# Folding Wv and Wd into W2 with unsplit fp32 products instead of three fp32r products

### Which function is being tuned?

```python
qn, kvn = layer_norm(x, g_q, be_q), layer_norm(ctx, g_kv, be_kv)
q = qn @ Wq.T + bq                # Wq 512x512
k = kvn @ Wk.T + bk               # Wk 512x384
v = kvn @ Wv.T + bv               # Wv 512x384
attn = softmax(q @ k.T)           # 224x750 per sequence
out = x + (attn @ v) @ Wd.T + bd  # Wd 512x512
```

### What does the change do?

TensorE multiplies the fp32 chunks of `wvd` as they were loaded, in the same place of its list: 12 products in place of 36. The four hi and four lo parts of Wv and of Wd are no longer made by ScalarE, VectorE and GpSimd. The two buffers for them are gone, and z_hi1 and the rows, which lay over them, have memory of their own.

```diff
@@ fold on TensorE
-                def part(l, r, start, done):
-                    for k in range(KC):
-                        last = nc.tensor.matmul(ps[:, W2_BANK0 + k, :], l[:, e, k * P:(k + 1) * P], r[:, e, KD:],
-                                                start=start, stop=done)
-                        if done:
-                            last.then_inc(w2_filled, 1)
-
-                pe.wait_ge(wv_hi_ready, e + 1)
-                pe.wait_ge(*wd_hi_of(e))
-                part(wvd_hi, wvd_hi, e == 0, False)
-                pe.wait_ge(wd_split, e + 1)
-                part(wvd_hi, wvd_lo, False, False)
-                pe.wait_ge(wv_split, e + 1)
-                part(wvd_lo, wvd_hi, False, e == EC - 1)
+                pe.wait_ge(wvd_loaded[e], 16)
+                for k in range(KC):
+                    last = nc.tensor.matmul(ps[:, W2_BANK0 + k, :], wvd[:, e, k * P:(k + 1) * P], wvd[:, e, KD:],
+                                            start=e == 0, stop=e == EC - 1)
+                    if e == EC - 1:
+                        last.then_inc(w2_filled, 1)
@@ ScalarE
-            hi_wv(0)
-            hi_wv(1)
             hi_wk(0)
-            hi_wv(2)
-            hi_wd(2)
-            hi_wv(3)
-            hi_wd(3)
             hi_wq(0)
@@ VectorE
-            hi_wd(0)
-            lo_wd(0)
-            hi_wd(1)
-            lo_wd(1)
             dve.wait_ge(k_rows_ready, 1)
...
-            lo_wd(2)
             dot_wk(1)
-            lo_wd(3)
             lo_wk(1)
@@ GpSimd
-            lo_wv(0)
-            lo_wv(1)
-            lo_wv(2)
             pool.wait_ge(vecs_loaded, 16)
             split_ck(0)
-            lo_wv(3)
             lo_wq(0)
```

More of the change, by code:

```diff
@@ L125, in program @@
         wvd = sb("wvd", [P, EC, KD + E])
+        z_hi = [sb("z_hi0", [P, MT, KD], F32R)]
         with ExitStack() as once:
[L127 to L132, removed]
+            xw = sb("xw", [P, QC, NB], on=once)
+        z_hi.append(sb("z_hi1", [P, MT, KD], F32R))
+        rows = [sb(f"rows{b}", [NR, M]) for b in range(PB)]
         pt = []
@@ L174, in program @@
         const_ready = sem("const_ready")
[L175 to L178, removed]
         w2_filled = sem("w2_filled")
@@ L269, in row_place @@
             return ps[0:NR, bank, at:at + (j1 - j0) * P]
-        def wd_hi_of(e):
-            return (wd_hi_dve, e + 1) if e < WD_DVE else (wd_hi_act, e - WD_DVE + 1)
         def rt_split_of(b, k):
@@ L286, in c_bank @@
             return ps[:, C_BANKS[b][k], 0:2 * N]
-        WD_DVE = 2
         XT_DVE = 2
@@ L573, in _ @@
         def _(act):
[L574 to L579, removed]
             def normalise_x(b):
@@ L749, in lo @@
                 nc.vector.tensor_tensor(into, source, hi.bitcast(F32), ALU.subtract).then_inc(done, 1)
[L751 to L757, removed]
             def scale_wk(e):
@@ L1014, in wk_bq @@
                                                ALU.mult)
[L1016 to L1019, removed]
             def lo_wq(e):
```

### Where does the old version spend its time?

One profiled execution on the slowest core, in us unless ns is written; L12 is line 12 of the kernel. 1 busy time (PEld: TensorE's weight loads), 2 busy tenths in 40 slices (PEclk: granted clock), 3 DMA queues, 4 the chain that ended last, 5 costly groups with the idle time before them and its releaser, 6 DMA issues.

```text
span 89.1 us, 1224 instructions; the slowest of 8 cores (87.3 to 89.1 us)
## 1 busy us (share of the span) xinstructions
PE 71.4 (80%) x395; PEld 63.0 (71%) x395; DVE 69.8 (78%) x156; ACT 49.8 (56%) x87; POOL 54.4 (61%) x60
## 2 busy tenths in 40 slices
PE   3949958998495998999999991394964999969980
PEld 3937627797584976899998890393953999769970
DVE  0037998996999699999966902999999999999560
ACT  5062249328966799494932899796682883220000
POOL 3008169998499999999899206699966039500000
PEclk9999999999999999999999999999999569999999
DMA  0979999999999999956700000000000000000342
GB/s 6 196 239 309 274 255 226 285 229 314 418 332 312 292 323 285 315 139 159 264 11 0 0 0 0 0 0 0 0 0 0 0 7 0 0 0 0 135 186 91
DMA packets 3574, 12.49 MB, mean 140 GB/s; under 512 B 528, under 2 KB 1168, under 8 KB 2928
## 3 DMA queue, kind: packets, MB, share of 16 engines
q1 hardware_dynamic: 3568, 12.41, 47.2%
HBM read 11.50 MB, written 0.92 MB: 139 GB/s over the span
## 4 chain that ended last, share of the span: by engine, by line
DVE 30%; PE 18%; DMA 16%; POOL 13%; ACT 9%; SPq 6%; issue 6%; POOLq 0%
DMA wq<-in_wq 16%; DVE prob L871 7%; PE ps L342 4%; ACT z L650 4%; DVE c_lo L749 4%; PE ps L344 4%; POOL z_rstd L1050 4%; PE ps L343 4%; PE ps L486 3%; DVE xt_lo L749 3%; POOL xw L1102 3%; POOL wq_lo L1023 2%; DVE a_lo L749 2%; DVE c_hi L894 2%; POOL rt_lo L1057 2%
## 5 line engine op out<-in xcount | busy, mean ns | idle before, releaser
L1063 POOL TENSOR_TENSOR z_lo<-z,z_hi 128x768 fp32r<-128x768 f32 x6 | 12.7, 2132 | 6.1 <-ACT z_hi L659 6.1
L502 PE MATMUL ps<-pt,z_hi 128*128 128x448 f32 x30 | 11.0, 405 | 0.0
L499 PE MATMUL ps<-pt,z_lo 128*128 128x224 f32 x36 | 9.5, 293 | 1.2 <-POOL z_lo L1063 1.2
L1018 POOL TENSOR_TENSOR wvd_lo<-wvd,wvd_hi 128x384 fp32r<-128x384 f32 x4 | 4.6, 1150 | 8.0 <-ACT wvd_hi L579 8.0
L499 PEld LDWEIGHTS ps<-pt,z_lo 128*128 128x128 f32 x36 | 7.7, 214 | 1.9 <-issue 1.2
L342 PE MATMUL ps<-rt_lo,g_hi 128*112 128x376 f32 x24 | 8.3, 347 | 0.1
L343 PE MATMUL ps<-rt_hi,g_lo 128*112 128x376 f32 x24 | 8.0, 334 | 0.0
L344 PE MATMUL ps<-rt_hi,g_hi 128*112 128x376 f32 x24 | 8.0, 334 | 0.0
L342 PE MATMUL ps<-wk_lo,wq_hi 128*128 128x386 f32 x16 | 5.6, 348 | 2.5 <-POOL wk_lo L1035 2.5
L486 PE MATMUL ps<-ident,prob 112*128 112x112 f32 x24 | 3.1, 276 | 5.5 <-DVE prob L871 5.5
L1068 POOL TENSOR_TENSOR w_lo<-w,w_hi 128x512 fp32r<-128x512 f32 x3 | 4.1, 1395 | 4.5 <-ACT w_hi L602 4.5
(11 more groups left out here) (118 smaller groups left out, 231.9 us busy)
## 6 DMA issues: line engine op xcount, KB each, us to landing
z<-in_ctx SPq DMA_DIRECT2D x2, 1152.0 KB, 20.7
raw_t<-in_ctx_cols SPq DMA_DIRECT2D x2, 1126.5 KB, 23.3
wvd<-in_wvd SPq DMA_DIRECT2D x4, 448.0 KB, 7.4
wq<-in_wq SPq DMA_DIRECT2D x4, 256.0 KB, 13.0
wd_rows<-in_wd_rows SPq DMA_DIRECT2D x1, 1024.0 KB, 22.1
x<-in_x SPq DMA_DIRECT2D x2, 448.0 KB, 13.8
x_cols<-in_x_cols SPq DMA_DIRECT2D x1, 896.0 KB, 5.3
wk<-in_wk SPq DMA_DIRECT2D x2, 384.0 KB, 10.2
```

The source lines that it names most:

```text
L499: last = nc.tensor.matmul(c_bank(b, k)[:, 0:N], z_lo[b][:, j, cols], pt[b][:, j, 0, :], start=False, stop=False)
L502: last = nc.tensor.matmul(c_bank(b, k), z_hi[b][:, j, cols], hi_lo, start=False, stop=j == MT - 1)
L1063: nc.gpsimd.tensor_tensor(z_lo[b][:, js, :], z[b][:, js, :], z_hi[b][:, js, :].bitcast(F32), ALU.subtract).then_inc(z_split[b], 1)
```

### What were the times without the change?

| what | us |
|---|---|
| time, median of 3 runs (lowest to highest) | 92.74 (92.72 to 92.97) |
| the profiled execution's own time | 90.92 |
| its span, slowest core (all cores) | 89.1 (87.3 to 89.1) |
| PE busy (TensorE matmul) | 71.4 (80%) |
| DVE busy (VectorE) | 69.8 (78%) |
| POOL busy (GpSimd) | 54.4 (61%) |
| ACT busy (ScalarE) | 49.8 (56%) |

### Faster or slower?

New time over old: 1.0176, so slower.

The changed kernel takes 93.04 us (median of 20 runs, 92.35 to 94.19), the kernel before 92.74 us (20 runs, 90.68 to 93.75). The ratio of the runs that count as undisturbed is 1.0176, with a 95% interval of 1.0111 to 1.0242: slower. The runs behind this ratio are those in which the two dies agree, and they may agree at a high or at a low TensorE clock. The medians of all runs differ by 0.3% only. That clock is what the change moves.

A forecast was written before the change was run, and what follows sets the result against it. The prediction took loads, not an engine, to bound the kernel where the change acts; the removed work lay ahead of 20.30 us, so the path sum was 0. It forecast 92.6 us, range 91.9 to 93.4 us.

The forecast's parts named there:

- That the path is bound by the loads up to 20 us: Chain of waits lies 13.94 us on loading wq chunk 2; ScalarE, idle 2.00 us, takes it at 20.30 us.
- 9.5 us of lo parts: Work removed ahead of 20.30 us: 4.9 us of VectorE and 4.6 us of GpSimd, claimed worth 0 on the path.
- What an unsplit product costs: In the fold from 6.0 us: twelve products may cost 1.1 us each unseen; 0.86 us estimated from four passes.
- Behind that point no instruction is taken away or moved. So the sum on the path is 0.: Behind 20.30 us, where ScalarE takes wq chunk 2, the instructions stay as they were; claimed effect on the path 0.
- rival for slower, a longer fold: At 1.35 us per product, fold ends 22.2 us, fold_a(2) starts 3 us late, kernel 94.7 us; slower overall: chance 0.22.

### Why was the prediction right and wrong?

**That the path is bound by the loads up to 20 us: right.** The prediction said that the work taken from the other engines lies ahead of a point where all of them wait for the third chunk of wq (the loaded Wq), and is worth nothing. At an equal clock a core takes 87.45 us with the change and 87.7 us without it, and 90.2 against 90.3 us at the lower clock. The prediction named 9.5 us of lo parts only; with the hi parts the three engines lost 14.2 us of busy time, and that was worth no more than the 0.25 us. In the first profiles ScalarE took up the chunk about 1 us earlier with the change (19.50 against 20.46 us, mean of eight cores). That was no gain of the change: another profile of the kernel before has it at 19.85 us, another of the changed one at 19.72 us.

**What an unsplit product costs: right.** The prediction gave twelve products up to 1.1 us each before they would delay anything, and an estimate of 0.86 us. They took 0.86 us at the full clock and 1.06 us (two steps of 0.53 us) at 0.81, and the fold was over at 17.7 us, as before.

**The step that failed: "Behind that point no instruction is taken away or moved. So the sum on the path is 0."** The list of instructions is unchanged there, but not the speed of TensorE. The prediction had no term for TensorE's clock, and so put the cost of a change of clock at nothing. The trace that it read could not warn of it: all cores of that execution had a mean clock of 0.957 or more, and it took 90.92 us where the median was 92.74 us. In the profiled execution of the changed kernel the clock of all eight cores fell to 0.81 of full speed at about 11 us, inside the fold, and was not full again in the remaining 78 us. Its rival for slower, a longer fold, named the wrong mechanism. That the measured 93.04 us is near the 92.6 us forecast is luck: the forecast knew nothing of the low clock, which the kernel before mostly has on some core as well.

**The main cause.** Unsplit fp32 products in the fold put more cores at a lowered TensorE clock. The two cores of a neighbouring pair always agree, so pairs are counted, and "low" means a mean granted clock under 0.90: 86 of 104 pairs (83%) were low with the change, 43 of 112 (38%) without it. A core at the lowered clock takes about 2.7 us more (90.2 against 87.45 us). Within one execution of a kernel in which TensorE multiplies unsplit but all hi and lo parts are still made, a low core took 90.7 us and a high one 87.0 us with the same program; the low one lost 1.5 us between 36 and 50 us, in the products for G and the scores, 0.7 us in the softmax and the context, and 1.1 us in the hidden product (8.88 against 7.75 us).

**What makes it fall.** The operands of the fold's products decide. With a tile of zeros in the place of Wv, which leaves W2 zero, and otherwise the instructions, the memory and the relief of the changed kernel, the time fell to 92.10 us and only 5 of 24 pairs were low. Those five had a mean clock of 0.86 to 0.87. In the traces a pair with such a mean (0.870 and 0.882) fell near 33 us, and every pair that fell in the fold, near 11 us, has 0.81 to 0.82. So by this mark no pair of 24 fell in the fold, against 84 of 104 with the change and 39 of 112 before it. Neither the relief of the other engines nor a TensorE without pauses is enough by itself, as the run with zeros had both.

Two more runs bear on the form of the product. With the unsplit products alone, and all hi and lo parts still made, 14 of 20 pairs were low. With four fp32r passes of the rounded copies back to back for each product 19 of 48 were low, as many as before the change. That speaks for the unsplit form itself. But the passes waited for their hi parts: from 6 to 10 us TensorE was busy for 3.1 us there and for 3.8 us in the changed kernel. How much of the share is the form and how much the denser start, with ordinary operands, is not settled.

A limit on what the array draws would do all this, but current was not measured: that the unsplit form draws more is argued from the counts. The Trainium skill ("TensorE: Matmul & The Clock Gate", Part 1) describes such a peak-current limiter, with a clock of 13/16, 0.8125, once three cores of a die run dense matmuls, and says that zeros don't trip it. The 0.81 and the run with zeros agree. Its statement that the whole die falls does not agree with the runs here: in 59 of 154 cases one pair of a die was low and the other not. Nor do the runs fit a fall whenever all cores are busy: 69 of 112 pairs of the kernel before kept the high clock.

**Why 2.7 us on a core is only 0.3 to 0.4 us on the kernel.** The slowest core sets the time, and 25 of 28 executions of the kernel before had a low pair already. Only the few without one were about 1 us faster (91.59 us). In the executions counted the change takes these away and adds low pairs to the rest: 93.04 against 92.63 us in the median. Such a difference of medians alone would show nothing: two sets of executions of the unchanged kernel, side by side, had 92.24 and 92.57 us. The counts of pairs show it. The ratio of 1.0176 (1.0111 to 1.0242) leaves about 91.4 us for the kernel before (93.0 / 1.0176), the level of its executions without a low pair, against executions of the changed kernel in which mostly all four pairs were low (10 of 12). That reading is argued: the clocks of the executions of the kernel before in that ratio are not on record.

**Open.** No trace shows where the clock falls in the kernel before; that it is mostly near the fold is an estimate from the mean clocks. With the unsplit products alone only five executions were counted, and fewer pairs were low (70% against 83%); whether the removed work adds to it is not settled.

### What carries over to other kernels?

A change that is neutral in the list of instructions can still change the clock of everything behind it: when TensorE's form of product changes, or its operands do, look at the granted clock of each core first, before any wait. Compare cores at equal clocks, and count in how many executions and cores each clock occurs. Where the slowest of eight cores sets the time, one lowered pair costs nearly as much as four, so such a cost shows little in the median and much in the best case.

### What did the runs show of the hardware?

- The granted clock is shared by pairs of neighbouring cores: in all 308 pairs of 77 executions both were low or both high, and in 59 of the 154 cases of a die one of its pairs was low and the other high.
- Once the clock had come down to 0.81 within the fold, it never came back to full before the end of the kernel, not after the softmax either, where TensorE was busy for 20.54 of 24 us and the mean clock was 0.72. So it was on every core with such a fall in the four executions traced.
- An unsplit fp32 product of 128x128 by 128x512 is two instructions, 0.43 us apart at the full clock and 0.53 us at 0.81, with a weight load of 0.19 and 0.22 us each.
- A fall of the clock can come later too: one pair of cores went from 1.00 to 0.81 near 33 us, in the dense products behind the folds, and ended at 90.2 and 89.4 us, like the pair that fell near 11 us (89.7 and 89.8 us).
- The values of the operands changed the clock, and so the time, of a kernel with the same instructions: with zeros in the place of Wv 21% of the pairs were low in place of 83%, and a low core took 90.05 us, a high one 87.35 us.
